# Attention probabilities turned by VectorE and exchanged by way of DRAM, in place of TensorE transposes

**Profile.** The page is one execution under the profiler, slowest core; times in us unless marked ns, Lnnn a source line. Parts: engine busy times, 40 slices in busy tenths (PEclk is TensorE's granted clock), DMA queues, the critical chain, the costliest instruction groups (busy, mean ns, idle before and its releaser), DMA issues.

```text
span 1739.0 us, 23571 instructions
## 1 busy us (share of the span) xinstructions
PE 1728.5 (99%) x8004; PEld 1444.5 (83%) x8004; DVE 1257.1 (72%) x2413; ACT 510.8 (29%) x871; POOL 582.9 (34%) x596
## 2 busy tenths in 40 slices
PE   9999999999999999999999999999999999999998
PEld 7888888888888888888888888888888888888887
DVE  7777868676777868679876677667766776677673
ACT  4333333233333334234322222222222212221221
POOL 3646565463646565561221112111211121112110
PEclk9999999999999999999999999999999999999999
DMA  8525262543525262554012021202120212021201
GB/s 281 170 85 179 81 223 85 169 138 129 167 89 186 77 214 85 175 198 161 25 49 74 24 72 48 72 24 72 48 72 24 72 48 72 24 72 48 72 0 49
DMA packets 102482, 172.00 MB, mean 99 GB/s; under 512 B 7218, under 2 KB 31026, under 8 KB 102452
## 3 DMA queue, kind: packets, MB, share of 16 engines
q1 hardware_dynamic: 101444, 168.73, 29.2%
q0 software_dynamic: 432, 1.84, 0.3%
q10 hardware_dynamic: 576, 1.05, 0.2%
HBM read 121.25 MB, written 50.34 MB: 99 GB/s over the span
## 4 chain that ended last, share of the span: by engine, by line
PE 96%; DVE 2%; DMA 1%; issue 0%; ACT 0%; POOL 0%; SPq 0%; POOLq 0%
PE psum L493 41%; PE psum L1090 26%; PE psum L1104 26%; PE psum L528 2%; DMA stage<-xT_in 1%; PE psum L535 0%; DMA v_rows<-v 0%; DVE hid_lo L1235 0%; DVE w_below L256 0%; DVE w2t L258 0%; DVE bn L1245 0%; DVE stage L1241 0%; DMA v_prev<-v_rows 0%; DVE weights L978 0%; PE psum L603 0%
## 5 line engine op out<-in xcount | busy, mean ns | idle before, releaser
L1104 PE MATMUL psum<-w2t,hid_hi 128*128 128x512 f32 x1024 | 398.5, 389 | 0.9 <-DVE hid_lo L1235 0.9
L1090 PE MATMUL psum<-x1T_hi,weights 128*128 128x512 f32 x1024 | 398.9, 390 | 0.0
L1090 PE MATMUL psum<-x1T_lo,weights 128*128 128x512 f32 x1024 | 398.4, 389 | 0.0
L1104 PE MATMUL psum<-w2t,hid_lo 128*128 128x512 f32 x1024 | 398.4, 389 | 0.0
L1142 ACT ACTIVATE hid<-psum,b_col 128x512 f32<-128x512 f32 x256 | 176.6, 690 | 707.0 <-PE psum L1090 707.0
L1233 DVE CAST hid_hi<-hid 128x512 fp32r<-128x512 f32 x240 | 116.6, 486 | 237.4 <-ACT hid L1142 236.4
L1104 PEld LDWEIGHTS psum<-w2t,hid_hi 128*128 128x128 f32 x1024 | 192.2, 188 | 41.4 <-issue 1.5
L1090 PEld LDWEIGHTS psum<-x1T_lo,weights 128*128 128x128 f32 x1024 | 192.5, 188 | 40.0
L1090 PEld LDWEIGHTS psum<-x1T_hi,weights 128*128 128x128 f32 x1024 | 192.0, 188 | 40.1 <-DVE weights L258 0.4
L1104 PEld LDWEIGHTS psum<-w2t,hid_lo 128*128 128x128 f32 x1024 | 192.1, 188 | 39.8
L1177 POOL TENSOR_TENSOR var_eps<-mean_var,pool_const 128x1 f32<-128x1 f32 x64 | 21.8, 340 | 561.8 <-DVE mean_var L1249 561.8
(11 more groups left out here) (113 smaller groups left out, 2733.6 us busy)
## 6 DMA issues: line engine op xcount, KB each, us to landing
v_rows<-v SPq DMA_DIRECT2D x64, 256.0 KB, 2.8
v_prev<-v_rows SPq DMA_DIRECT2D x64, 256.0 KB, 2.6
v_next<-v_rows SPq DMA_DIRECT2D x64, 256.0 KB, 3.0
rows<-x_in SPq DMA_DIRECT2D x64, 256.0 KB, 4.1
x_scratch<-rows SPq DMA_DIRECT2D x64, 256.0 KB, 2.0
stage<-x_scratch SPq DMA_DIRECT2D x16, 1024.0 KB, 5.4
stage<-xT_in SPq DMA_DIRECT2D x30, 512.0 KB, 5.0
out<-stage SPq DMA_DIRECT2D x15, 1024.0 KB, 4.2
```

The lines of the kernel that those rows point to most:

```text
L1090: mm = pe.matmul(main_ps[f % 2], w1t[:, d, f * P:(f + 1) * P], part[:, u, d, :], start=(d == 0 and part is x1T_hi), stop=(d == KD - 1 and ...
L1104: mm = pe.matmul(out_ps[t], part[:, f % 4, t * P:(t + 1) * P], w2t[:, f, :], start=(f == 0 and part is hid_hi), stop=(f == KF - 1 and part ...
```

**Timings so far.**

| | before |
|---|---|
| median of 3 runs | 1740.03 us |
| the profiled execution: its time / its span | 1740.77 / 1739.0 us |
| PE busy | 1728.5 us, 99% |
| DVE busy | 1257.1 us, 72% |
| ACT busy | 510.8 us, 29% |
| POOL busy | 582.9 us, 34% |
| granted TensorE clock, mean | 1.00 |
| chain that ended last, by engine | PE 96%, DVE 2%, DMA 1% |
| attention's tile products (L493) in that chain | 41% |
| transposes of the probabilities (L528) in that chain | 2% |

**Task.**

```python
q, k, v = jnp.split(x @ W_qkv + b_qkv, 3, axis=-1)
A = softmax(where(tril, (q @ k.T) / sqrt(d), -inf))
C = w0 * v_prev + w1 * v + w2 * v_next
out = A @ C - diag(A)[:, None] * (w2 * v_next)
x = layernorm(x + out)
x = layernorm(x + (gelu(x @ ternary(W1).T + b1) @ ternary(W2).T + b2))
```

**Patch.** In batches 0 to 6, tiles 2 to 6, and in the last batch tiles 2 to 4, the probabilities are no longer transposed by TensorE. ScalarE writes the exponentials with the columns regrouped, VectorE transposes them in place in 32x32 blocks, four DMAs (one for each 32 partitions) store them in DRAM, and one DMA loads them with the blocks in their turned places into `pT_raw`, a buffer in SBUF. The high part is then copied by ScalarE and the low part subtracted by VectorE from that buffer instead of from PSUM. For these tiles the high part comes after the exponential of the next tile on ScalarE (except in the last iteration), and the low part after the row maximum, the normalization and the block transpose of the next tile on VectorE. The loads of the next batch's xT are issued one iteration later. Tiles 0, 1 and 7 stay on TensorE.

```diff
-X_AT = (1, 2, 3, 4)
+X_AT = (2, 3, 4, 5)
+FIRST_TURN = 2
+ON_PE_LAST = 5
+def on_pe(i, last):
+    return i < FIRST_TURN or i >= (ON_PE_LAST if last else NT - 1)
...
+            def store_p(b, i):
+                sp.wait_ge(p_turns, turn_use(b, i))
+                n = (i + 1) * P
+                for g in range(NQ):
+                    if g == NQ - 1:
+                        wait_full(sp, b, ("av", i - 2))
+                    sp.dma_start(p_view(i)[g], probs[g * Q:(g + 1) * Q, i % 2, 0:n].rearrange(
+                        "j (r m) -> j r m", r=NQ)).then_inc(p_stored, 16)
+            def load_p(b, i):
+                sp.wait_ge(p_stored, turn_use(b, i) * (NQ * 16))
+                sp.wait_ge(p_split, turn_use(b, i) * (NQ * 16))
+                n = (i + 1) * P
+                sp.dma_start(pT_raw[:, 0:n],
+                             p_turned[i % 2, 0:P * n].rearrange("(p n) -> p n", p=P)).then_inc(p_landed, 16)
...
                     if it + LEAD < NT:
                         store_v(b, it + LEAD)
+                    if it >= 1 and not on_pe(it - 1, last):
+                        load_p(b, it - 1)
+                    if it + LEAD < NT:
                         shifts(b, it + LEAD)
+                    if not last and it in X_AT:
+                        load_xT(b + 1, X_AT.index(it))
...
                     if it >= 3:
                         store(b, it - 3)
-                    if not last and it in X_AT:
-                        load_xT(b + 1, X_AT.index(it))
+                    if not on_pe(it, last):
+                        store_p(b, it)
...
-                    if it >= 1:
-                        transposes(b, it - 1)
+                    if it >= 1 and on_pe(it - 1, last):
+                        transposes(b, it - 1, last)
...
+            def turn_probs(b, i):
+                dve.wait_ge(probs_ready, b * NT + i + 1)
+                p = probs[:, i % 2, 0:(i + 1) * P]
+                dve.transpose(p, p).then_inc(p_turns, 1)
...
+                if not on_pe(i, last):
+                    act.wait_ge(p_landed, turn_use(b, i) * 16)
+                    n = (i + 1) * P
+                    act.copy(blocks(pT_hi[:, i % 2, 0:n], i + 1), quads(pT_raw[:, 0:n], i + 1)).then_inc(p_hi_done, 1)
+                    return
...
+                if not on_pe(i, last):
+                    dve.wait_ge(p_hi_done, turn_use(b, i))
+                    n = (i + 1) * P
+                    dve.tensor_tensor(blocks(pT_lo[:, i % 2, 0:n], i + 1), quads(pT_raw[:, 0:n], i + 1),
+                                      blocks(pT_hi[:, i % 2, 0:n], i + 1), ALU.subtract).then_inc(p_split, NQ * 16)
+                    return
...
                     if it >= 1:
-                        row_scales(b, it - 1)
-                        probs_low(b, it - 1)
+                        row_scales(b, it - 1, last)
+                    if it >= 1 and on_pe(it - 1, last):
+                        probs_low(b, it - 1, last)
...
                     row_max(b, it)
...
                     if it >= 3:
                         normalize(b, it - 3)
+                    if not on_pe(it, last):
+                        turn_probs(b, it)
+                    if it >= 1 and not on_pe(it - 1, last):
+                        probs_low(b, it - 1, last)
```

More of the change, by code:

```diff
@@ L67 @@
 SPLIT_AT = 14
-Q = 32
 LN_AT = 2
@@ L86, with tr_groups, tr_use, quads @@
 MAIN_PER = len(MAIN_USE) // 2
-TR_USE = {name: n for n, name in enumerate((i, g) for i in range(NT) for g in range(i // 4 + 1))}
-TR_PER = len(TR_USE) // 2
+FIRST_TURN = 2
+NTURN = NT - 1 - FIRST_TURN
+ON_PE_LAST = 5
+Q = 32
+NQ = P // Q
 def main_use(name):
     return MAIN_USE[name] % 2, MAIN_USE[name] // 2
-def tr_use(name):
-    return TR_USE[name] % 2, TR_USE[name] // 2
+def on_pe(i, last):
+    return i < FIRST_TURN or i >= (ON_PE_LAST if last else NT - 1)
+def tr_groups(i):
+    return [(0, i)] if i < FIRST_TURN else [(0, 0), (1, 1)]
+def tr_use(b, i, last):
+    return b * 2 + (0 if i < FIRST_TURN else i - ON_PE_LAST + 1 if last else 1)
+def quads(tile, n):
+    return tile.rearrange("p (g k q) -> p k g q", g=NQ, k=n, q=Q)
+def blocks(tile, n):
+    return tile.rearrange("p (k g q) -> p k g q", g=NQ, k=n, q=Q)
+def turn_use(b, i):
+    return b * NTURN + i - FIRST_TURN + 1
 def score_spans(it):
@@ L128, in build @@
     v_rows = nc.dram_tensor("v_rows", (S + 2, D), F32, kind="Internal").ap()
+    p_turned = nc.dram_tensor("p_turned", (2, P * S), F32, kind="Internal").ap()
     psum = ctx.enter_context(nc.psum_tensor("psum", [P, 8, BANK], F32))
@@ L190, in build @@
         c_sum = sb(att, "c_sum", [2, D])
-        y_first = sb(att, "y_first", [KD, P])
+        with ExitStack() as under:
+            y_first = sb(under, "y_first", [KD, P])
+        pT_raw = sb(att, "pT_raw", [(NT - 1) * P])
         pT_hi = sb(att, "pT_hi", [2, S], F32R)
@@ L305, in attention @@
         thi_done = sem("thi_done")
+        p_turns = sem("p_turns")
+        p_stored = sem("p_stored")
+        p_landed = sem("p_landed")
+        p_hi_done = sem("p_hi_done")
+        p_split = sem("p_split")
         score_full = sems("score_full", 2)
@@ L390, in shifts, with p_view @@
                     load_shifted(b, i, 1, v_next, next_landed)
+            def p_view(i):
+                n = (i + 1) * P
+                return p_turned[i % 2, 0:P * n].rearrange("(r j g m) -> g j r m", r=NQ, j=Q, g=NQ)
+            def store_p(b, i):
[12 more added lines that the diff above has]
+                             p_turned[i % 2, 0:P * n].rearrange("(p n) -> p n", p=P)).then_inc(p_landed, 16)
             def batch(b, last):
@@ L518, in v_tile, with transposes @@
                     (wv_hi, xT_hi), (wv_hi, xT_lo), (wv_lo, xT_hi))]).then_inc(main_full[s], 1)
-            def transposes(b, i):
+            def transposes(b, i, last):
                 pe.wait_ge(probs_ready, b * NT + i + 1)
-                for g in range(i // 4 + 1):
-                    s, k = tr_use((i, g))
-                    pe.wait_ge(tr_taken[s], b * TR_PER + k + FREE)
+                for g, s in tr_groups(i):
+                    pe.wait_ge(tr_taken[s], tr_use(b, i, last) + FREE)
                     for j in range(4 * g, min(4 * g + 4, i + 1)):
@@ L547, in scores @@
                     pe.wait_ge(xT_ready, b * NXC + it * P // XC + 1)
+                if it >= 2:
+                    pe.wait_ge(probs_ready, b * NT + it - 1)
                 q = slice(it % (NT // 2) * P, (it % (NT // 2) + 1) * P)
@@ L553, in scores, with values @@
                 mm.then_inc(score_full[it % 2], 1)
-            def values(b, i):
+            def values(b, i, last):
                 s = main_free(b, ("av", i))
-                for g in range(i // 4 + 1):
-                    t, k = tr_use((i, g))
-                    pe.wait_ge(tr_taken[t], b * TR_PER + k + 1 + FREE)
+                if on_pe(i, last):
+                    for _, t in tr_groups(i):
+                        pe.wait_ge(tr_taken[t], tr_use(b, i, last) + 1 + FREE)
+                else:
+                    pe.wait_ge(p_split, (turn_use(b, i) + 1) * (NQ * 16))
                 pe.wait_ge(c_ready, b * NT + i + 1)
@@ L580, in batch @@
                     if it >= 2:
-                        values(b, it - 2)
-                transposes(b, NT - 1)
-                values(b, NT - 2)
+                        values(b, it - 2, last)
+                transposes(b, NT - 1, last)
+                values(b, NT - 2, last)
                 if last:
@@ L591, in batch @@
                     first_chunk()
-                values(b, NT - 1)
+                values(b, NT - 1, last)
             def first_chunk():
                 for s in tr_taken:
-                    pe.wait_ge(s, B * TR_PER + FREE)
+                    pe.wait_ge(s, tr_use(B - 1, NT, True) + FREE)
                 pe.wait_ge(x1_loaded[0], 16)
@@ L658, in batch @@
                                 sum_abs(b, 1)
-                    if it >= 1:
-                        probs_hi(b, it - 1)
+                    if it >= 1 and (it == NT - 1 or on_pe(it - 1, last)):
+                        probs_hi(b, it - 1, last)
                         scale_diag(b, it - 1)
@@ L664, in batch @@
                     a, n = score_at(it), (it + 1) * P
-                    act.activation(probs[:, it % 2, 0:n], score_ps[it % 2][:, a:a + n], ACT.Exp,
-                                   scale=-1.0, bias=neg_max[:, it:it + 1],
+                    p, ps = probs[:, it % 2, 0:n], score_ps[it % 2][:, a:a + n]
+                    if not on_pe(it, last):
+                        p, ps = quads(p, it + 1), blocks(ps, it + 1)
+                    act.activation(p, ps, ACT.Exp, scale=-1.0, bias=neg_max[:, it:it + 1],
                                    accum_out=row_sum[:, it:it + 1]).then_inc(probs_ready, 1)
+                    if it >= 1 and not (it == NT - 1 or on_pe(it - 1, last)):
+                        probs_hi(b, it - 1, last)
+                        scale_diag(b, it - 1)
```

(40 more changed lines are left out.)

**Estimate beforehand.** TensorE was taken to bound attention: 21.5 us fewer transposes alone would give 1718.5 us. New waits left a net gain of 4 us in seven batches and about 1 us in the last: 1735 us, range 1720 to 1755.

**Outcome.** Run time went up by 5.2%.

The changed kernel takes 1830.74 us (median of 4 runs, 1828.34 to 1835.11) against 1739.97 us (median of 4 runs): 1.0521 times the time before, 95% interval 1.0508 to 1.0534, or 91 us slower. All of it lies in attention. From one batch's first scores to the next batch's, 97.5 us pass before and 107 to 112 us after.

What follows compares the result with a forecast made beforehand.

Steps and rivals of the forecast that it cites:

- Removing 187 transposes: TensorE in attention: 25 fewer transposes in each of seven batches, 12 in the last; at most 21.5 us go, giving 1718.5 us.
- VectorE's added block transposes: VectorE before tile 7's row maximum: it comes 3 to 4 us later against TensorE's order, so TensorE waits about 2 us.
- the exchange itself costs little: Trip of the probabilities through DRAM: stores and load should be back before TensorE asks for their tile; little cost.
- The way to be slower: Tile 4's exchange falls among loads of xT and rows: 2 us more in seven batches, 1749 us; any slowdown over 0.2%: 0.35.
- TensorE never pauses at full clock: TensorE in attention: it bounds the time, so work removed comes off the end unless a new wait takes it back.

**Why the prediction was wrong.**

The forecast was 1735 us, slightly faster, with 1720 to 1755 as its range; 1830.7 us were measured. The main cause is an order on three engines: the change also put ScalarE's scaling of v_next behind the next tile's exponential, in lines that the diff above leaves out. With that scaling alone put back in front, the changed kernel took 1781.0 us, 50 of the 91 us less. Of the other 41 us, 12 went when the tiles besides no longer waited for the trip of their probabilities through DRAM, and 29 stayed.

- *Removing 187 transposes takes at most 21.5 us off TensorE.* TensorE does execute 187 instructions fewer. The sum of its waits (69.7 us) and its lower clock (up to 44 us) less this saving comes to 92 us, near the measured difference: the saving was outweighed.
- *VectorE's added block transposes, 1.05 and 1.25 us for tiles 5 and 6, delay tile 7.* They take 0.97 and 1.11 us. Added alone to the kernel before they cost nothing (1740.7 us, 1.0004 times, interval 0.9994 to 1.0013). In combination with a shorter TensorE, a wait at tile 7 did come, and it was under-priced: 3.5 to 5.1 us in each of the first seven batches, where about 2 us were forecast.
- *The stores and the load should be back before TensorE asks for their tile, so the exchange itself costs little.* This is the step that failed. In the fourth batch tile 4 is turned at 408.3 us; its low part starts at 420.96; TensorE waits 2.49 us for it and VectorE stands 4.77 us ahead of it. Two terms were missing. The first is 4 us between the block transpose and the first store. SyncE stood at a v_next load which waits for GpSimd, which waits for the scaling that the change had moved. With only that load issued behind the stores, and the scaling left late, the kernel took 1799.2 us (one run): 31.5 us of the 50 went this way. The second is the round trip, 9.2 us even when the stores start at once. With the scaling put back, and the loads reading other bytes so that no tile waited for its own stores, the time was 1769.4 us (one run), 12 us less than with the scaling put back alone.
- *The way to be slower: VectorE stands 2 us or more in front of tile 4's low part and the delay arrives at tile 7, 1749 us.* The stand and the place where it arrives are as it happened. The reason given, loads of xT and rows in the exchange's way, was not the main one: the hold of SyncE was. And its price, 2 us in a batch, was far too low: each batch became about 11 us longer.
- *TensorE never pauses at full clock.* It held before, and the forecast had no term for its end. In the fourth batch, after waits of 2.5 and 5.1 us, the granted clock fell to its lower level for some 3 us each time. Filling the waits with matmuls that nobody reads raised the mean clock from 0.976 to 0.991 and gave back only 5 us (one run), or some 9 if what the filling itself cost is added, so the lower clock is mostly a symptom.

Of the 50 us, 18.2 did not go by SyncE's order. The late scaling alone, on the kernel before, cost 7 us. In the changed kernel it moves GpSimd's additions and taps to where VectorE reads two SBUF operands. With the scaling put back, VectorE's product and sum for C and their low part took 0.68, 0.69 and 0.66 us between the row maxima of tiles 5 and 6, and the next low part 0.66. With the scaling late and only SyncE's order mended they took 1.77, 1.58, 1.55 and 1.52 us, while GpSimd was at work. The Trainium skill, "SBUF — State Buffer", section "Who interferes with whom", says that a VectorE instruction with two SBUF inputs contends with a GpSimd instruction that reads SBUF; these durations agree. They make 3.7 us in this batch; two normalizations were 0.8 us quicker, which leaves the 2.9 us by which tile 7's row maximum came later after tile 5's (25.0 against 22.1 us). Seven such batches would be 20 us, an estimate close to the 18.2. No run moved GpSimd's work by itself, so this is read from the traces and not isolated.

The last 29 us, which remain when no tile waits for its own round trip, are argued and not shown by a run of their own. There VectorE has less than 1 us idle between the row maxima of tiles 5 and 7 of the fourth batch, which lie 20.9 us apart; before they lay 18.0 us apart (375.04 to 392.99). The two block transposes in between make 2.1 us of the growth, and the two normalizations 1.6 (1.42 and 1.36 us, before 0.54 and 0.61), each begun 0.2 us behind GpSimd's addition to rows; 0.65 us of idle time went. TensorE's work in between has become 1.4 us shorter. TensorE therefore gains more than 4 us on VectorE, 1.6 us of which were slack before, and waits for it at tile 7 in every batch: 3.0 us in this one, 25.4 us in the first seven.

**What to carry to other kernels.**

When a step is taken off the bounding engine and replaced by a chain over other engines and DRAM, follow each semaphore of that chain through the program order of every queue that it passes: here one statement that moved along on ScalarE held, by way of GpSimd and SyncE, stores that have no data in common with it. Price the round trip with the wait ahead of the first store, issue, landing of store and load, and the first reader; then ask which in-order engine stands while it runs. And when two engines are both near their limit in a stretch, taking work off one of them may gain nothing there unless the other gets shorter too; here that part is argued, not isolated.

**What the runs showed of the hardware.**

- Four stores of 80 KB with 640 bytes in a run, and one load of 320 KB, among other loads, with the moved scaling put back: 9.2 us from the end of the transpose to the first reader. The queue took 2.55 us to issue the four stores, the last landed 4.4 us after its issue began, and the load took 2.8 us.
- In the fourth batch waits of TensorE of 2.5 and 5.1 us were each followed by about 3 us at the lower clock; during the longer wait itself the granted clock still stood at 1.00 for most of the time. A low mean clock (0.976) looked like 44 us; with 28 of these taken back by filling the waits, the time fell by 5 us (one run).
- In-place block transposes of 128x640, 128x768 and 128x896 float32 on VectorE took 0.85, 0.97 and 1.11 us. The same transposes into a buffer that nobody reads, put into the kernel before, whose VectorE is 72% busy, cost nothing measurable.
- A VectorE product of two 128x512 float32 operands in SBUF took 0.68 us, and 1.77 us while GpSimd was at work.
